# Attention weights loaded by column halves, and the first stripe's V projected half by half into four buffers

## The edit

Each attention weight is now loaded in two pieces of 512 columns over all rows, with a semaphore for each piece, and a projection waits only for the piece that it reads. In stripe 0 the order of V's chunks is all four blocks of the first column half, then all four of the second, and blocks 2 and 3 go into `xn2s`, two buffers that otherwise hold the normalized x1. In SyncE's queue the loads of x blocks 4 and 5 now stand ahead of the four V stores of stripe 0.

```diff
+    def v_chunk(s, r):
+        return (r % 4, r // 4) if s == 0 else (r // 2, r % 2)
...
+        def v_buf(s, b):
+            if s == 0 and b >= 2:
+                return xn2s[b - 2][:].rearrange("p a b -> p (a b)")
+            return Vn[b % 2][:]
...
-        s_w = [s_(f"w{i}") for i in range(4)]
+        s_w = [s_(f"w{i}") for i in range(8)]
...
                 def store_v(s, b):
-                    sy.wait_ge(s_pjev, 24 * s + 2 * b + 2)
+                    sy.wait_ge(s_pjev, 24 * s + (2 * b + 2 if s else b + 5))
...
-                            Vn[b % 2][64 * ii:64 * ii + 64].rearrange("g (t d) -> g t d", d=64)
+                            v_buf(s, b)[64 * ii:64 * ii + 64, :].rearrange("g (t d) -> g t d", d=64)
                         ).then_inc(s_v2st[b % 2], 16)
...
-                store_v(0, 0)
-                store_v(0, 1)
-                sy.wait_ge(s_w[1], 32)
+                sy.wait_ge(s_w[3], 16)
                 load_x(4)
                 load_x(5)
-                store_v(0, 2)
-                store_v(0, 3)
+                for b in range(4):
+                    store_v(0, b)
                 load_x(6)
                 load_v2(0)
...
                 def qkv(q):
-                    if q in (0, 8, 16):
-                        t.wait_ge(s_w[q // 8], 32)
+                    if q in (0, 4, 8, 12, 16, 20):
+                        t.wait_ge(s_w[q // 4], 16)
...
-                            lhsT = src[:, j, (r // 2) * 128:(r // 2 + 1) * 128]
-                            rhs = WvS[:, j, (r % 2) * 512:(r % 2 + 1) * 512]
+                            b, half = v_chunk(s, r)
+                            lhsT = src[:, j, b * 128:(b + 1) * 128]
+                            rhs = WvS[:, j, half * 512:(half + 1) * 512]
...
                 def out_proj(f):
-                    if f == 0:
-                        t.wait_ge(s_w[3], 32)
+                    if f < 2:
+                        t.wait_ge(s_w[6 + f], 16)
...
                         if m >= 2:
                             a.wait_ge(s_x2st[m % 2], 16 * (m // 2))
+                        else:
+                            a.wait_ge(s_v2l[0], 16)
                         a.copy(xn2s[m % 2][:], pX[:]).then_inc(s_xTev, 1)
...
                     if r < 8:
-                        n = 2 * s + r // 4
-                        if n:
-                            a.wait_ge(s_v2st[r // 2 % 2], 32 * n)
-                        a.copy(Vn[r // 2 % 2][:, (r % 2) * 512:(r % 2 + 1) * 512],
+                        b, half = v_chunk(s, r)
+                        if s:
+                            a.wait_ge(s_v2st[b % 2], 32 * (2 * s + b // 2))
+                        a.copy(v_buf(s, b)[:, half * 512:(half + 1) * 512],
                                pJ[q % 2][:]).then_inc(s_pjev, 1)
...
                     for half in range(2):
-                        gp.dma_start(WS[:, 4 * half:4 * half + 4, :],
-                                     src[:, 4 * half:4 * half + 4, :]).then_inc(s_w[i], 16)
+                        gp.dma_start(WS[:, :, half * 512:(half + 1) * 512],
+                                     src[:, :, half * 512:(half + 1) * 512]
+                                     ).then_inc(s_w[2 * i + half], 16)
```

## The computation

```
b, s, dm = x.shape            # 4, 8192, 1024
h, hd = 16, 64
# x = x + attn(layernorm(x));  x = x + ffn(layernorm(x))
Q = (x @ Wq.T).reshape(b, s, h, hd)
K = (x @ Wk.T).reshape(b, s, h, hd)
V = (x @ Wv.T).reshape(b, s, h, hd)
scores = einsum('bshd,bstd->bsht', Q, K) / sqrt(hd)   # over the 16 heads of one token
attn = softmax(scores, axis=-1)
out = einsum('bsht,bstd->bshd', attn, V).reshape(b, s, dm) @ Wfc.T
# ffn: h = silu(x @ wg.T) * (x @ wu.T); h @ wd.T, hidden 3072, int weights times 1/127
```

## Baseline

| what | value |
|---|---|
| time, median of 3 runs | 1692.14 us (lowest 1689.51) |
| the profiled execution's own time | 1688.44 us |
| its span, slowest core | 1686.9 us (fastest core 1679.3) |
| TensorE busy | 1580.8 us, 94% of the span |
| VectorE, ScalarE busy | 585.5 us, 571.4 us |
| TensorE busy from 40 to 60 us | 0.00 us |
| TensorE busy from 90 to 100 us | 3.33 us of 10 |
| granted TensorE clock from 40 to 60 us, then 80 to 90 us | 0.51 and 0.50, then 1.00 |

### Profiler output for the unedited kernel

How to read it: one execution, slowest core, us unless ns; L and a number is a source line. 1 busy time by engine, 2 the same in 40 slices (tenths; PEclk the granted TensorE clock), 3 DMA queues, 4 the chain that set the end, 5 groups by cost and what they waited for, 6 DMA issues and landing times.

```text
span 1686.9 us, 27304 instructions; the slowest of 8 cores (1679.3 to 1686.9 us)
## 1 busy us (share of the span) xinstructions
PE 1580.8 (94%) x9216; PEld 766.1 (45%) x9216; DVE 585.5 (35%) x1411; ACT 571.4 (34%) x1730; POOL 106.9 (6%) x127
## 2 busy tenths in 40 slices
PE   4479999999999975799999999999999999999998
PEld 1135555555555543344444444444444444444443
DVE  1026776776766676111111121111111121111211
ACT  2258787787877753110110110110110110110110
POOL 2011121111211101000000000000000000000000
PEclk9689999999999988899999999999999999999999
DMA  9737669777687532971201202102102102102001
GB/s 181 130 94 165 165 167 197 166 192 157 176 192 147 137 113 94 298 251 50 75 0 54 73 0 63 63 1 74 52 1 76 50 1 75 50 1 81 20 1 50
DMA packets 117638, 165.87 MB, mean 98 GB/s; under 512 B 73728, under 2 KB 73728, under 8 KB 115712
## 3 DMA queue, kind: packets, MB, share of 16 engines
q1 hardware_dynamic: 106368, 136.86, 27.7%
q0 software_dynamic: 11136, 27.27, 10.4%
HBM read 140.51 MB, written 69.21 MB: 124 GB/s over the span
## 4 chain that ended last, share of the span: by engine, by line
PE 59%; DMA 0%; SPq 0%; DVE 0%; issue 0%; DVEq 0%
PE pG L709 20%; PE pU L715 20%; PE pD L728 20%; DMA wgu_s<-d_wgu 0%; SPq L663 0%; DVE yt L760 0%; DVEq L759 0%; SPq L678 0%
## 5 line engine op out<-in xcount | busy, mean ns | idle before, releaser
L740 ACT ACTIVATE sg<-pG 128x512 bf16<-128x512 f32 x192 | 114.6, 597 | 834.6 <-PE pG L709 834.6
L709 PE MATMUL pG<-x2s,wgu_s 128*128 128x512 bf16 x1536 | 364.5, 380 | 13.9 <-DMA wgu_s<-d_wgu 13.9
L715 PE MATMUL pU<-x2s,wgu_s 128*128 128x512 bf16 x1536 | 363.1, 379 | 0.0
L728 PE MATMUL pD<-wd_s,hT 128*128 128x512 bf16 x1536 | 332.8, 379 | 0.0
L752 DVE SCALAR_TENSOR_TENSOR hT<-pU,sg 128x512 bf16<-128x512 f32 x192 | 132.7, 691 | 550.5 <-PE pU L715 527.4
L709 PEld LDWEIGHTS pG<-x2s,wgu_s 128*128 128x128 bf16 x1536 | 150.6, 98 | 196.0 <-issue 15.8
L715 PEld LDWEIGHTS pU<-x2s,wgu_s 128*128 128x128 bf16 x1536 | 150.4, 98 | 181.7 <-issue 0.8
L728 PEld LDWEIGHTS pD<-wd_s,hT 128*128 128x128 bf16 x1536 | 150.3, 98 | 181.2
L459 ACT ACTIVATE A<-pS,nmx 128x128 bf16<-128x128 f32 x512 | 179.8, 377 | 38.4 <-DVE nmx L528 37.3
L322 PE MATMUL pJ<-WvS,xnT 128*128 128x512 bf16 x512 | 125.3, 395 | 33.3 <-ACT Vn L433 28.5
L760 DVE SCALAR_TENSOR_TENSOR yt<-pD,yt 128x512 f32<-128x512 f32 x64 | 44.2, 691 | 287.3 <-PE pD L728 287.3
(11 more groups left out here) (42 smaller groups left out, 820.7 us busy)
## 6 DMA issues: line engine op xcount, KB each, us to landing
xr<-x SPq DMA_DIRECT2D x34, 512.0 KB, 6.5
d_x<-xr SPq DMA_DIRECT2D x32, 512.0 KB, 6.7
yt<-d_x SPq DMA_DIRECT2D x32, 512.0 KB, 3.2
y<-yt SPq DMA_DIRECT2D x32, 512.0 KB, 3.7
xt<-x SPq DMA_DIRECT2D x30, 512.0 KB, 5.4
d_wgu<-wgu POOLq DMA_DIRECT2D x24, 512.0 KB, 7.6
wgu_s<-d_wgu SPq DMA_DIRECT2D x24, 512.0 KB, 18.5
d_V<-Vn SPq DMA_DIRECT2D x64, 128.0 KB, 5.6
```

Source lines behind the costliest of these rows:

```text
L709: mm = t.matmul(pG[h % 2][:], wgu[:, h, 0, j * 128:(j + 1) * 128], x2[s % 2][:, :, j * 128:(j + 1) * 128], start=(j == 0), stop=(j == 7))
L715: mm = t.matmul(pU[h % 2][:], wgu[:, h, 1, j * 128:(j + 1) * 128], x2[s % 2][:, :, j * 128:(j + 1) * 128], start=(j == 0), stop=(j == 7))
L728: mm = t.matmul(pD[n % 4][:], hT[:, k, tb * 128:(tb + 1) * 128], wds[:, k, half * 512:(half + 1) * 512], start=(k == 0), stop=(k == 23))
L740: a.activation(sg[i % 2][:], pG[i % 2][:], AF.Silu, bias=0.0, scale=DEQ).then_inc(s_silu, 1)
```

## Forecast, written ahead of the run

Start-up bounds the kernel to about 121 us, then TensorE. Block 6's gain of at most 13 us, less 3 us for smaller packets and 2 us for load 7, leaves about 8: 1690 - 8 = 1682 us, range 1672 to 1693.

## Measured

Change in run time: -0.59%.

The kernel after takes 1681.72 us (median of 5, 1679.87 to 1683.48) against 1692.14 us; the ratio is 0.9941 with a 95% interval of 0.9928 to 0.9953. It is faster by 0.6%, about 10 us, and inside the predicted range. In some executions of these kernels half of the cores run at a lower granted clock and take longer; every ratio, and every time in the table of experiments, leaves those out. The profiled execution took 1683.48 us, with a span of 1682.0 us on its slowest core, core 7 (1669.5 us on the fastest).

A forecast was written before the change was run, and what follows sets the result against it.

The forecast's parts named there:

- The start bounds, and what it saves reaches the end: Up to about 121 us start-up bounds the kernel, then TensorE; a microsecond won in the start should reach the end.
- V ends near 40 us and K near 54 us: In the start: all eight V chunks evicted without waiting for a store; V ends near 40 us, K (13.98 us) near 54.
- Not 28 us, since x block 6 is the next chain: Before Q's eviction: removing the 28.2 us wait gains less, since ScalarE must first compute x block 6's scale.
- Block 6 is read 13 us earlier at most, less 3 us for smaller packets: Block 6 readable near 77 us instead of 90.09, a gain of 13 us at most; 3 us off for half-size packets.
- The 3 us taken off for smaller packets: In the weight loading: an estimated 3 us off the gain for weight pieces of half the packet size.
- 2 us taken off because load 7 stands behind V's reload: In SyncE's queue: an estimated 2 us off the gain, as load 7 stands behind V's reload, which waits for stores.
- The sum was 8 us: Total gain at the start: 13 us at most, less 3 us and 2 us, leaving about 8 us.
- The prediction's strongest case for the other side: Weight loading: unchanged time per packet ends weights some 50 us later, about 35 reaching the end; slower by over 2%: 0.04.

## Afterwards

### Why the prediction was right

The main cause of the gain is that the eviction of the first stripe's V no longer waits for a store. Before, TensorE stood still for 28.2 us because ScalarE could not evict V's third block: its buffer was still being stored, and the store was held up in the transfer queues. ScalarE's timeline in the kernel before, slowest core, shows that wait of 30.24 us and what ended it, the store to `d_V`:

```profile
65.21 1.07 ACT L433 CAST Vn<-pJ 128x512 bf16<-128x512 f32 x2 [30.24 <-DMA d_V<-Vn]
```

With four buffers TensorE's wait is 0.3 us. Two kernels that differ in the two more buffers and in the order of V's chunks that goes with them (both with the weights in row groups and with x blocks 4 and 5 loaded ahead of the stores) took 1694.48 us without them and 1680.54 us with them, 13.9 us apart, and V began at 24.7 us in both. The two other parts of the change do not carry it: the column halves alone gave 1691.39 us and the new load order alone 1694.48 us, against 1691.55 us. Whether the new load order helps or costs once the buffers are there was not run.

In what follows, x is loaded in blocks of 128 tokens; ScalarE computes a layernorm scale for each before GpSimd normalizes it, and the start ends with the first score matmul of the attention ("scores"). The prediction's steps, in order:

- **The start bounds, and what it saves reaches the end.** This held. The first score matmul came 8.8 us earlier on the mean of the cores and the time fell by 10 us; the 1.6 us between them are not explained. Across all kernels tried, scores began at means from 100.7 to 121.2 us and the times went from 1674.85 to 1694.48 us, nearly microsecond for microsecond.
- **V ends near 40 us and K near 54 us.** They ended at 37.45 and 51.41 us. The forecast is what follows from V's old start at 24.61 us; with the weights in column halves V began at 22.02 us.
- **Not 28 us, since x block 6 is the next chain.** This held and is where the other 18 us went. TensorE's new wait is 25.3 us for Q's eviction, which stands on ScalarE behind block 6's scale. With that scale moved behind Q's first six chunks, and block 6 read at the same time, this wait went, scores came 8.2 us earlier and the kernel took 1674.85 us; what stayed is a wait of 18.8 us for block 6's transposes.
- **Block 6 is read 13 us earlier at most, less 3 us for smaller packets.** That made 10 us; measured on the mean of the cores it was 11.7 us (89.3 to 77.6 us). The forecast gave two reasons, the load's place behind all V stores and transfer engines that are full until about 72 us; the runs tell them apart. With its load moved ahead of four of the eight stores block 6 was issued 11.3 us earlier but read only 3.6 us earlier, as the transfer engines were still full until about 71 us. So the engines set more of it than the place.
- **The 3 us taken off for smaller packets.** With the weight pieces in row groups again, block 6 came 1.5 us earlier and scores 2.5 us, each within the spread of the cores, and the time of 1680.54 us cannot be told from 1681.72 us. The prediction had one effect of the smaller packets, a longer loading of the weights; the runs show a second one against it, that they let SyncE's loads pass sooner (0.89 us to issue loads 4 and 5, and 14.02 us with row groups).
- **2 us taken off because load 7 stands behind V's reload.** V is read back from DRAM in SyncE's queue between loads 6 and 7. Block 7 was read 9.8 us earlier where block 6 gained 11.7 us; the difference is 1.9 us.

The prediction does not say why block 6's load was late in the kernel before, and it was not the stores. SyncE had issued the last of them at 74.07 us and then waited 11.5 us for GpSimd to normalize block 4, whose buffer block 6 takes. Waits of SyncE's queue, and the timeline, kernel before, slowest core:

```profile
SPq L214 <- POOL xn L604: 29.2, 5, 11.5
```

```profile
82.44 1.17 ACT L445 CAST KT<-pJ 64x512 bf16<-64x512 f32 x2 [0.56 <-PE pJ L322]
83.51 0.29 ACT L405 ACTIVATE lg<-mv,c_eps 128x1 f32<-128x1 f32 x1
...
84.39 1.20 POOL L604 TENSOR_SCALAR xn<-xt,nm,rs 128x1024 bf16<-128x1024 f32 x1 [64.10 <-ACT rs L408]
```

Block 4 had been read at 71.37 us, but its scale stands on ScalarE behind the eviction of K's sixth chunk, which came only at 82.44 us because V had been late. So the wait for V's eviction held block 6's load too, by way of ScalarE's order; with that gone, the load could move up as far as the stores ahead of it let it, to 73.11 us.

The sum was 8 us and the measured gain is 10 us. The prediction took its 8 us from 1690 us, 2 us under the measured 1692.14 us; the two differences cancel, and that 1682 us came within 0.3 us of 1681.72 us is luck. The prediction's strongest case for the other side, that a packet of half the size takes as long as a whole one and the time goes to 1727 us, did not come. The weights' queue took 43.8% of 16 engines over 150 us with 8608 packets and, on the same core, 37.8% with 4512: 9 us more of all engines, where the same time per packet would have added some 50 us. The last weight piece landed about 9 us later (71.5 us instead of 62.6 us on that core).

### What to carry to other kernels

When a long wait is taken away, look for the next event that its engine's program order asks for, and forecast the gain as the shift of that event, not as the wait: here a wait of 28.2 us went and the event, the reading of x block 6, moved by 11.7 us. A load has two delays, its place in the issuing queue and the backlog in the transfer engines behind it: moved up by 11.3 us in the queue, block 6 was read 3.6 us earlier. An engine that serves two chains in program order (here ScalarE, with evictions and scales) turns a late load into a stall of work that does not need it: with the scales of blocks 6 to 8 behind the evictions, the first score matmul came 8.2 us earlier.

### What the runs showed of the hardware that was not expected

With one queue's packets at half the size, another queue's small packets got through faster. SyncE's queue has four transfers of mask rows into the tiles of K and Q, in runs of 256 bytes, which do not differ between the kernels; the duration in the rows is how long the issuing held SyncE. Timeline of the kernel before and then of the kernel after, slowest core of each:

```profile
8.74 14.14 SPq L260 DMA_DIRECT2D KT<-mk  x1
...
22.93 12.16 SPq L260 DMA_DIRECT2D QT<-mk  x1
```

```profile
8.38 7.82 SPq L271 DMA_DIRECT2D KT<-mk  x1
16.24 6.69 SPq L271 DMA_DIRECT2D QT<-mk  x1
```

With weight packets of half the size, the last two of them were issued in 14.5 us instead of 26.3 us. It goes with the weight pieces and not with the rest of the change: with the column halves alone the two took 8.89 and 6.66 us, and with all of the change but the column halves 14.20 and 12.38 us. The Trainium skill's page "DMA: Bandwidth & Descriptors", section "Queues, rings and completion order", says that each transfer engine takes turns between the queues packet by packet. If a packet of that rule is what the profile counts as one, which no run here shows, SyncE's packets wait for one weight packet per turn, and half as large a packet halves the wait: these rows agree (7.82 against 14.14 us, 6.69 against 12.16 us).

The granted clock of TensorE fell to half during the new wait as it had during the old one: it was 0.50 (1.2 GHz) from 70 to 80 us in the kernel after and 0.50 from 50 to 60 us in the kernel before, both stretches without a matmul, and 1.00 (2.4 GHz) from 40 to 50 us after, when TensorE was busy. Q's first eight matmuls after the wait took 3.57 us, and eight of the same shape before it 1.89 us:

```profile
52.79 1.89 PE L332 MATMUL pJ<-xnT,WqS 128*128 128x512 bf16 x8 [1.39 <-ACT KT L457]
...
82.67 3.57 PE L332 MATMUL pJ<-xnT,WqS 128*128 128x512 bf16 x8 [25.26 <-ACT QT L459]
```

So exchanging one long wait for another did not save this cost.
